# An attention and mixture-of-experts layer: where the gate bias, the ranks and the softmax denominators are computed, and the order of GpSimd's work

**Trace summary.** How to read it: one execution, slowest core, us unless ns; L and a number is a source line. 1 busy time by engine, 2 the same in 40 slices (tenths; PEclk the granted TensorE clock), 3 DMA queues, 4 the chain that set the end, 5 groups by cost and what they waited for, 6 DMA issues and landing times.

```text
span 769.4 us, 28560 instructions
## 1 busy us (share of the span) xinstructions
PE 672.9 (87%) x7061; PEld 584.9 (76%) x7062; DVE 594.9 (77%) x1925; ACT 554.5 (72%) x1507; POOL 570.6 (74%) x710
## 2 busy tenths in 40 slices
PE   3589889898898998989888894499999999999995
PEld 1467777677776776767777773399999999999994
DVE  1479999999999999999999995366666666666663
ACT  3468878788787888878888773277777777777772
POOL 5655877878788787887878746277878788887786
PEclk9999999999999999999999996599999999999998
DMA  1866746455464554646546561245555555555453
GB/s 55 204 172 171 209 127 169 121 151 153 123 175 121 151 148 131 174 117 153 142 130 170 150 159 50 70 61 68 72 66 69 68 69 69 69 69 67 64 69 39
DMA packets 105676, 88.76 MB, mean 115 GB/s; under 512 B 12440, under 2 KB 90912, under 8 KB 105632
## 3 DMA queue, kind: packets, MB, share of 16 engines
q1 hardware_dynamic: 80960, 68.95, 34.8%
q0 software_dynamic: 24096, 19.03, 19.0%
q10 hardware_dynamic: 576, 0.27, 0.1%
HBM read 51.87 MB, written 36.32 MB: 115 GB/s over the span
## 4 chain that ended last, share of the span: by engine, by line
PE 39%; POOL 16%; issue 16%; DMA 12%; DVE 11%; SPq 3%; DVEq 1%; ACT 1%; POOLq 1%; ACTq 0%
PE psS L1129 8%; PE psT L1129 7%; PE psQ L1141 7%; PE psR L1141 7%; POOL routed_rows L574 6%; DMA kp<-qk_parts 5%; DMA qk_parts<-parts 3%; DVE pT L812 3%; SPq L466 2%; PE psO L1005 2%; PE psS L981 2%; POOL parts L597 2%; POOL rest L595 2%; DMA out<-yw,xr 2%; POOL rstd L581 1%
## 5 line engine op out<-in xcount | busy, mean ns | idle before, releaser
L643 ACT ACTIVATE ex<-psS,nmax 128x256 f32<-128x256 f32 x512 | 216.0, 478 | 65.6 <-DVE nmax L774 58.5
L623 POOL DMA_INDIRECT out<-yw,xr x136 | 211.6, 1556 | 66.6 <-issue 29.1
L774 DVE TENSOR_REDUCE nmax<-psS 128x2 f32<-128x512 f32 x256 | 172.8, 675 | 36.3 <-PE psS L981 35.0
L574 POOL DMA_INDIRECT routed_rows<-rows,posi x128 | 127.2, 993 | 67.8 <-DVE posi L822 35.9
L812 DVE SCALAR_TENSOR_TENSOR pT<-adj_in,psT 128x512 f32<-128x512 f32 x256 | 170.7, 667 | 0.5 <-PE psT L990 0.4
L990 PE MATMUL psT<-ident,ex 128*128 128x128 f32 x1024 | 156.0, 274 | 0.0
L943 DVE TENSOR_SCALAR hT<-psT,b1T 128x128 f32<-128x128 f32 x272 | 83.0, 346 | 86.0 <-PE psT L1129 85.8
L990 PEld LDWEIGHTS psT<-ident,ex 128*128 128x128 f32 x1024 | 121.7, 142 | 3.9 <-issue 0.2
L981 PE MATMUL psS<-kp,qp 96*128 96x256 bf16 x512 | 100.0, 277 | 23.7 <-DMA kp<-qk_parts 22.5
L1005 PE MATMUL psO<-pT,vaug 128*32 128x128 f32 x2048 | 83.1, 280 | 25.9 <-DVE pT L812 25.8
L725 ACT ACTIVATE hT<-psS,b1T 128x128 f32<-128x128 f32 x272 | 83.8, 359 | 9.7 <-issue 6.7
(11 more groups left out here) (149 smaller groups left out, 1105.5 us busy)
## 6 DMA issues: line engine op xcount, KB each, us to landing
qk_parts<-parts SPq DMA_DIRECT2D x32, 384.0 KB, 2.7
xr<-routed_rows SPq DMA_DIRECT2D x136, 65.0 KB, 2.0
adj_in<-in_adj_t SPq DMA_DIRECT2D x32, 256.0 KB, 3.4
qp<-qk_parts SPq DMA_DIRECT2D x32, 192.0 KB
kp<-qk_parts SPq DMA_DIRECT2D x32, 192.0 KB
xin<-in_x SPq DMA_DIRECT2D x32, 128.0 KB, 3.4
qp<-qk_parts SPq DMA_DIRECT2D x32, 128.0 KB
kp<-qk_parts SPq DMA_DIRECT2D x32, 128.0 KB
```

Source lines behind the costliest of these rows:

```text
L574: g.indirect_dma_start(xs, bass.IndirectOffsetOnAxis(ap=posi[:, q, k:k + 1], axis=0), rows[:, q, c, s, :], None).then_inc(s_sc[q], DMA)
L623: g.indirect_dma_start(out, bass.IndirectOffsetOnAxis(ap=xr[:, v, D:D + 1].bitcast(U32), axis=0), yw[:, v, :], None, compute_op=ALU.add).t ...
L643: ins = s.activation(ex[:, m % 2, j * N:(j + 1) * N], psS[:, m % 2, j * N:(j + 1) * N], ACT.Exp, bias=nmax[:, m % 4, j:j + 1])
L774: v.tensor_reduce(nmax[:, (m + 2) % 4, :], psS[:, m % 2, :].rearrange("p (j k) -> p j k", j=2), AX.X, ALU.max, negate=True).then_inc(s_max, 1)
```

**Old kernel.**

| what | value |
|---|---|
| time, median of 3 runs | 770.95 us (770.29 to 771.91) |
| time of the profiled execution | 771.12 us |
| span in its trace | 769.4 us |
| TensorE (PE) busy | 672.9 us, 87% |
| VectorE (DVE) busy | 594.9 us, 77% |
| ScalarE (ACT) busy | 554.5 us, 72% |
| GpSimd (POOL) busy | 570.6 us, 74% |
| one batch of the first stage (nmax of the same group at 301.99 and 315.71 us) | 13.7 us |

**Computes.**

```python
# x: (32, 256, 128), adj: (32, 256, 256); 8 heads of 16; 8 experts, hidden 512, top 2
def attention(h, adj):                       # per batch and head
    scores = q @ k.T / 4 + log(adj + 1e-6)
    return softmax(scores) @ v               # heads joined, then @ Wo.T + bo

x = x + attention(layernorm(x), adj)
h = layernorm(x)
gate_scores = h @ Wg.T + bg                  # (tokens, 8)
topk_scores, topk_idx = top_k(gate_scores, 2)
probs = softmax(topk_scores)
y = sum(probs[k] * (relu(h @ W1[e_k].T + b1[e_k]) @ W2[e_k].T + b2[e_k]) for k in (0, 1))
x = x + y
```

**Patch.** Five things change. The gate bias is split into three bf16 rows once, and TensorE adds it to the gate scores by a matmul with ones; `max` and `max_index` read the scores in PSUM. ScalarE computes the denominator 1 + exp(gap) in place of VectorE. The ranks go to `psQ`, the bank of the queries, instead of `psR`, and TensorE no longer waits there for the residual sum. Ranks, totals and base are joined in one addition, into a `posn` of two buffers whose last column group is the new base. On GpSimd the splitting of batch b+2 comes ahead of the addition of `bo` to the residual rows of batch b+3.

```diff
@@ -209,14 +209,16 @@
         shift2 = sb("shift2", [P, NC])
         rows = sb("rows", [P, 2, NC, SLOTS, ROW])
         x2T = sb("x2T", [P, N])
-        gate = sb("gate", [P, NC, E])
+        bg_part = sb("bg_part", [P, 3, E], BF16)
+        bg_rest = sb("bg_rest", [P, 2, E])
+        bg_rows = sb("bg_rows", [P, E], BF16)
         top = sb("top", [P, NC, 8])
         topi = sb("topi", [P, NC, 8], U32)
         onehot = sb("onehot", [P, NC, SLOTS, E], BF16)
         egap = sb("egap", [P, NC])
         den2 = sb("den2", [P, NC])
-        base = sb("base", [P, E])
-        posn = sb("posn", [P, NC, E])
+        one = sb("one", [P, 1])
+        posn = sb("posn", [P, 2, NC + 1, E])
         possel = sb("possel", [P, NC, SLOTS, E])
         posi = sb("posi", [P, 2, NC * SLOTS], U32)
 
@@ -581,11 +586,6 @@
                     link(g.tensor_tensor(rstd[:, q, :], var_e[:, :], neg_half[:, :], ALU.pow))
                     link(g.tensor_tensor(shift[:, q, :], mv[:, q, :, 0], rstd[:, q, :], ALU.mult))
                     g.tensor_tensor(shift[:, q, :], shift[:, q, :], minus1[:, :], ALU.mult).then_inc(s_rstd, 1)
-                    if isinstance(b, int) and b == -3:
-                        pool.wait_ge(s_w, DMA * 7)
-                    pool.wait_ge(s_xin[q], DMA * (h + 1))
-                    g.tensor_tensor(chunks(x1[:, tile_span((b + 3) * NC, NC)]), chunks(xin[:, q, :]),
-                                    bo_bc[:, :].unsqueeze(1).broadcast_to([P, NC, D]), ALU.add).then_inc(s_xb, 1)
                 if isinstance(b, int) and b == -1:
                     later_constants()
                 if has(b, 2, NB):
@@ -596,6 +596,14 @@
                     link(g.tensor_tensor(part_of(q, 1), halves(qk), part_of(q, 0), ALU.subtract))
                     g.tensor_tensor(part_of(q, 2), halves(rest), part_of(q, 1),
                                     ALU.subtract).then_inc(s_parts, 1)
+                if has(b, 3, NB):
+
+                    h, q = use(i, par, 3)
+                    if isinstance(b, int) and b == -3:
+                        pool.wait_ge(s_w, DMA * 7)
+                    pool.wait_ge(s_xin[q], DMA * (h + 1))
+                    g.tensor_tensor(chunks(x1[:, tile_span((b + 3) * NC, NC)]), chunks(xin[:, q, :]),
+                                    bo_bc[:, :].unsqueeze(1).broadcast_to([P, NC, D]), ALU.add).then_inc(s_xb, 1)
                 if has(b, -1, NB):
 
                     ge_apart(pool, s_ln2, b)
@@ -694,7 +702,9 @@
                         for c in range(NC):
                             ins = s.activation(egap[:, c:c + 1], top[:, c, 0:1], ACT.Exp,
                                                bias=top[:, c, 1:2], scale=-1.0)
-                        ins.then_inc(s_gexp, 1)
+                        ins.then_inc(s_gap, 1)
+                        ge_apart(act, s_gap, b - 1)
+                        s.activation(den2[:, :], egap[:, :], ACT.Identity, bias=one[:, 0:1]).then_inc(s_gexp, 1)
                     if m == 7 and has(b, 1, NB):
                         _, q = use(i, par, 1)
                         if isinstance(b, int) and b == -1:
@@ -759,6 +769,17 @@
                 v.tensor_copy(wgT[:, :], psX[:, 0:E]).then_inc(s_wts, 1)
                 dve.wait_ge(s_w, DMA * 7)
 
+            def gate_bias():
+
+                link.count(v.memset(bg_rows[:, :], 0.0))
+                link(v.tensor_copy(bg_part[:, 0, :], bg_bc[:, :]))
+                link(v.tensor_tensor(bg_rest[:, 0, :], bg_bc[:, :], bg_part[:, 0, :], ALU.subtract))
+                link(v.tensor_copy(bg_part[:, 1, :], bg_rest[:, 0, :]))
+                link(v.tensor_tensor(bg_rest[:, 1, :], bg_rest[:, 0, :], bg_part[:, 1, :], ALU.subtract))
+                link(v.tensor_copy(bg_part[:, 2, :], bg_rest[:, 1, :]))
+                for k in range(3):
+                    v.tensor_copy(bg_rows[32 * k:32 * k + 1, :], bg_part[32 * k:32 * k + 1, k, :]).then_inc(s_bg, 1)
+
             def body(b, i, par):
 
 
@@ -783,9 +804,9 @@
                         link.count(v.reciprocal(rec[:, :].unsqueeze(2),
                                                 psR[:, :].rearrange("p (k w) -> p k w", w=VW)[:, :, HD:HD + 1]))
                     if m == 4 and last:
-                        ge_apart(dve, s_gin, b - 1)
-                        for c in range(NC):
-                            link.count(v.max(top[:, c, :], gate[:, c, :]))
+                        ge_apart(dve, s_gate, b - 1)
+                        for c in range(NC):
+                            link.count(v.max(top[:, c, :], psX[:, c * E:(c + 1) * E]))
                     if m == 6 and tail:
                         ge_apart(dve, s_y, b)
                         ge(dve, s_xb, b)
@@ -795,11 +816,12 @@
                         for c in range(NC):
                             link.count(v.bn_stats(stats2[:, c, :], x1[:, tile_span((b - 1) * NC + c, 1)]))
                     if m == 7 and last:
-
-                        link.after()
-                        v.tensor_tensor(base[:, :], psR[:, NC * E:(NC + 1) * E], base[:, :], ALU.add).then_inc(s_rin, 1)
-                        dve.wait_ge(s_gexp, b - 1)
-                        link.count(v.tensor_scalar(den2[:, :], egap[:, :], 1.0, None, ALU.add))
+                        ge_apart(dve, s_rank, b - 1)
+                        ge(dve, s_rin, b - 2)
+                        v.tensor_tensor(posn[:, q2, :, :],
+                                        psQ[:, 0:(NC + 1) * E].rearrange("p (c e) -> p c e", c=NC + 1),
+                                        posn[:, 1 - q2, NC, :].unsqueeze(1).broadcast_to([P, NC + 1, E]),
+                                        ALU.add).then_inc(s_rin, 1)
 
                     if has(b, 0, NB):
 
@@ -826,10 +848,6 @@
                         ge_apart(dve, s_xin[q3], DMA * (h3 + 1))
                         for c in range(NC):
                             link.count(v.bn_stats(stats[:, c, :], xin[:, q3, c * D:(c + 1) * D]))
-                    if m == 3 and last:
-                        dve.wait_ge(s_gate, b - 1)
-                        v.tensor_tensor(gate[:, :, :], psX[:, 0:NC * E].rearrange("p (c e) -> p c e", c=NC),
-                                        bg_bc[:, :].unsqueeze(1).broadcast_to([P, NC, E]), ALU.add).then_inc(s_gin, 1)
                     if m == 2 and tail:
                         link.after_apart()
                         v.tensor_tensor(on[:, :].rearrange("p (k d) -> p k d", d=HD),
@@ -845,9 +863,13 @@
                     if m == 4 and last:
                         link.after_apart()
                         for c in range(NC):
-                            link.count(v.max_index(topi[:, c, :], top[:, c, :], gate[:, c, :]))
+                            ins = v.max_index(topi[:, c, :], top[:, c, :], psX[:, c * E:(c + 1) * E])
+                            if c < NC - 1:
+                                link.count(ins)
+                        ins.then_inc(s_gin, 1)
                     if m == 5 and last:
                         link.after()
+                        dve.wait_ge(s_gin, b - 1)
                         v.tensor_tensor(
                             onehot[:, :, :, :], psX[:, N:N + E].unsqueeze(1).unsqueeze(1).broadcast_to([P, NC, SLOTS, E]),
                             topi[:, :, 0:SLOTS].unsqueeze(3).broadcast_to([P, NC, SLOTS, E]),
@@ -859,17 +881,12 @@
                             if c < NC - 1:
                                 link.count(ins)
                         ins.then_inc(s_ln2, 1)
-                    if m == 6 and last:
-                        dve.wait_ge(s_rank, b - 1)
-                        ge(dve, s_rin, b - 2)
-                        link.count(v.tensor_tensor(posn[:, :, :], psR[:, 0:NC * E].rearrange("p (c e) -> p c e", c=NC),
-                                                   base[:, :].unsqueeze(1).broadcast_to([P, NC, E]), ALU.add))
                     if m == 7 and last:
-                        link.after()
-                        ge(dve, s_top, b - 1)
+                        dve.wait_ge(s_rin, b - 1)
                         link.count(v.tensor_tensor(possel[:, :, :, :], onehot[:, :, :, :],
-                                                   posn[:, :, :].unsqueeze(2).broadcast_to([P, NC, SLOTS, E]),
+                                                   posn[:, q2, 0:NC, :].unsqueeze(2).broadcast_to([P, NC, SLOTS, E]),
                                                    ALU.mult))
+                        dve.wait_ge(s_gexp, b - 1)
                         link.count(v.reciprocal(rows[:, q2, :, 0, D + 1:D + 2], den2[:, :].unsqueeze(2)))
                     if isinstance(b, int) and b == -3 and m == GR - 1:
                         small_weights()
@@ -1011,6 +1029,8 @@
                 for m in range(GR):
                     if isinstance(b, int) and b == 0 and m == 0:
                         pe.wait_ge(s_late, 1)
+                    if isinstance(b, int) and b == 2 and m == 0:
+                        pe.wait_ge(s_bg, 3)
```

(33 more changed lines are left out.)

**Effect.** The edit saved 1.1% of the run time.

The changed kernel takes 762.39 us (median, 761.7 to 765.5), the kernel before 770.62 us in the same comparison: a ratio of 0.9894, 95% interval 0.9876 to 0.9913. That is 8.2 us saved, where 12 were forecast. The span in the trace falls by 8.8 us, from 769.4 to 760.6, and 8.5 of them lie in the first stage: the last posi, the addition that ends the working out of a batch's row positions, starts at 480.60 us before and at 472.11 after.

A forecast was written before the change was run, and what follows sets the result against it. The prediction took VectorE to bound each 13.7 us batch: of 0.80 us taken off it, about 0.7 is time and 0.4 is kept, x 31 = 12 us, so 771 - 12 = 759 us, range 752 to 767.

The forecast's parts named there:

- VectorE is what bounds it: 32-batch attention stage: VectorE bounds a batch of 13.7 us, busy 96.3 of 100 from 200 to 300 us.
- waited for VectorE's own queue and not for TensorE: End of a batch: pT at 316.81 waited for VectorE's queue, as its transposes began at 314.96 and took 0.60 us.
- 0.80 us leave VectorE, about 0.7 of it time, 0.4 of it kept: Per batch, gate addition 0.17 us, denominator 0.49 and one addition 0.14 leave VectorE; 0.4 kept is likeliest.
- Two side sums of the prediction: Whole kernel: 764 us if half is lost to waits; 772 if longer paths cost 0.8 us a batch.
- The gate bias by TensorE and the joined addition: VectorE, per batch: the gate addition leaves, 0.17 us, and one of two additions of posn's size, 0.14 us.
- reading the scores in PSUM costs little: VectorE's max and max_index: reading the scores from PSUM may cost 0.1 us back per batch.
- Ranks in psQ spare TensorE a wait for the residual sum: TensorE, attention stage: ranks in psQ spare it a wait for the residual sum; no size given.
- The splits come ahead, so the store and the loads start that much earlier: GpSimd: splitting ahead of the residual addition, 0.73 us, starts the store and the loads that much earlier.
- The cost on other engines: ScalarE gets one small activation in a gap of over 1 us, TensorE two tiny matmuls of about 0.2 us.

**Why the prediction was right in its sign and too high in its gain.**

The prediction gave 759 us, within 752 to 767; the kernel before took 770.6 us and the changed one 762.4.

**The main cause.** The kernel before was not bound by VectorE's work. Each batch of 13.70 us was a loop through two engines: GpSimd took 11.74 us from the row positions to the end of its last query/key split; VectorE's addition 1 + exp(gap), two elements long, could not finish before that split did; 1.94 us later the next positions were ready. Moving that addition to ScalarE opened the loop: with this alone the kernel took 766.1 us, 4.8 less than before, and with the whole change but this addition back on VectorE it took 778.1 us (a part of which may come from a wait that stands elsewhere in that form). Taking two tiny multiplications off GpSimd, and nothing off VectorE, brought the old kernel from 770.2 to 762.1 us.

**"VectorE is what bounds it", from its 96.3 busy of 100: this step failed.** A busy share counts an instruction that is held as work. The prediction also read from the trace that VectorE's next product (pT, at 316.81 us) waited for VectorE's own queue and not for TensorE. That is so, but the queue was itself held: the addition ahead of it ran from 316.38 to 316.89 us, and GpSimd's split ended at 316.87. The Trainium skill says in "SBUF — State Buffer", in the section "SBUF: two separate sides", that VectorE and GpSimd share one pair of SBUF ports as an exclusive lock, and that an operation of VectorE in a two-port mode or with two SBUF inputs competes for it. The traces agree for two instructions: the addition ended 0.02 us after GpSimd's split (289.52 and 289.50) and took 0.16 us where GpSimd ran nothing large; the selection of the row positions, with two SBUF inputs, was held for up to 0.70 us in the changed kernel, and with one input moved to PSUM it took 0.185 us on average, also beside the same GpSimd instruction. For the selection that run shows the second read from SBUF as the cause; for the addition the port is argued from the ends that coincide and was not tried by itself. By that page of the Trainium skill the lock is held for the whole instruction; of GpSimd's power operation on two elements (289.77 to 290.48 in the kernel before) the trace shows no such effect, as the selection ran within it in 0.18 us. Recorded spans on GpSimd are rough.

**"0.80 us leave VectorE, about 0.7 of it time, 0.4 of it kept": mis-sized.** Of the 0.49 us counted for the addition 1 + exp(gap) about 0.33 were a wait, as the same trace had it at 0.16 us where nothing large ran on GpSimd. Kept per batch were 13.70 - 13.42 = 0.28 us, not 0.4. The limit on the other side is GpSimd's list, 13.43 us a batch without any wait; the prediction did not name that engine as a bound, as its share was only 80.5 of 100. Its list is full of short gaps, such as the 0.30 us ahead of each further indirect write and 0.85 us ahead of the first, which are not counted as busy. VectorE became early instead. With the held selection freed as well, by a copy of its input to PSUM, the kernel took 765.4 us (ratio 0.9914, changed kernel 0.9894): no gain. Two side sums of the prediction do not follow from their own terms: half of 0.7 us lost gives 760 us and half of 0.4 gives 765, not 764, and 0.8 us of cost against 0.7 saved gives some 774 us, not 772.

**The gate bias by TensorE and the joined addition were counted as 0.3 us a batch: no gain seen.** With all of the change but the new order on GpSimd the kernel took 767.1 us; with the denominator alone 766.1 us, and their intervals overlap. Both had the old order on GpSimd; in the new order the two were not tried. That reading the scores in PSUM costs little was right, 160 against 153 ns for each `max` and 167 against 158 for each `max_index`.

**"Ranks in psQ spare TensorE a wait for the residual sum": right.** The kernel before had it wait there 19 times in 260 us, 4.5 us in all, and the changed kernel does not; no gain can be seen from it in the 767.1 us above.

**"The splits come ahead, so the store and the loads start that much earlier": the order gained, but not by the loads alone.** With the residual addition put back ahead of the split, the kernel took 767.1 us instead of 762.4; the traces, and the ratios to the kernel before, put the order's part nearer to 3.5 us. TensorE waited 7.6 us for keys instead of 4.8 in the same 260 us. Some 2 us of the order's part are not the load: GpSimd's starts of a batch, where nothing holds it, are 13.43 and 13.57 us apart in turn in the old order, 13.36 and 13.51 in the new one, 0.065 us a batch or about 2 us in 31. How the rest divides was not tried, nor was the new order alone in the kernel before.

**The cost on other engines: right.** ScalarE's activation takes 0.30 us and lies in its wait for VectorE's maxima of the scores, and TensorE's two bias matmuls take 0.17 us each. The forecast of 759 us was 3.4 us too low, the range 752 to 767 held the time, and faster was the likely side; but the sum reached it with the wrong bound, and that the range held is in part luck. A right sum would have been: a batch becomes GpSimd's own 13.43 us, 0.27 us less, which is 8 us in 31 batches, to 762 or 763 us.

**What to carry to other kernels.**

- An instruction of VectorE that is far too long for its size, and whose end follows GpSimd's and not its own start, is being held by GpSimd, and the SBUF port that the two share is the first suspect. Line up ends, not starts, and compare with a stretch where GpSimd is quiet. Give such work to ScalarE, or read one input from PSUM.
- When batches repeat to 0.03 us, look for a closed loop through several engines; the regularity alone is no proof of one. Its time is the sum of its segments, and the cure may be on the engine with the lower busy share.
- Before adding up savings on the busiest engine, lay out the next engine's list without its waits. Its length is the least that a batch can take, and so the limit of the gain.

**What the runs showed of the hardware that was not expected.**

- A two-element addition on VectorE lasted from 0.16 to 0.67 us, by what GpSimd was doing. bn_stats (0.49 us for two) and the PSUM-reading operations kept their lengths beside the same GpSimd instructions.
- The hold need not cost anything where VectorE is ahead anyway: the selection of the row positions grew from 0.18 to 0.35 us on average in a kernel that became 8.2 us faster, and freeing it gained nothing (765.4 against 762.4 us).
- On GpSimd a small instruction costs more than its record: a multiplication recorded at 0.20 us takes 0.28 us with the wait behind its predecessor (two in turn started at 312.17 and 312.45 us before the change). Removing two of them per batch moved the changed kernel by 7.8 us, 762.4 to 754.6.
